# Moving the last token's row fetch from a GpSimd gather to 112 single-row transfers of the sync engine

### What is the reference?

```python
kv_scores, indices = _pk(x, Wq_pk, pk_keys)          # 8 heads x 16 chosen rows per token
offsets = jnp.arange(HEADS, dtype=indices.dtype) * NUM_KV
ind = indices + offsets[None, None, :, None]
k = jnp.einsum('bnhk,bnhkd->bnhd', kv_scores, keys_table[ind])
v = jnp.einsum('bnhk,bnhkd->bnhd', kv_scores, values_table[ind])
sim = jnp.einsum('bihd,bjhd->bhij', q, k)            # causal softmax and output follow
```

### Which lines change?

GpSimd no longer gathers for token 112: the seventh of the eight chunks shrinks from 11 gathers to 10, and there are 98 gathers an element. VectorE copies the row numbers of the last token to a small integer tile. The sync engine waits for them, loads 16 at a time into registers, and issues one 512-byte transfer for each of the 112 rows, into one of two homes that alternate between elements. TensorE waits for those rows before the last matmul of the last chunk, which now takes them in place of the gathered tile. Some small tiles move into space of weights that are spent, and one wait of VectorE ahead of the row numbers is on the sum of the element two before instead of on its gathers.

```diff
-CHUNKS = [14] * 4 + [11, 11, 11, 10]
+CHUNKS = [14] * 4 + [11, 11, 10, 10]
+LAST_ROWS = GP // 4
...
-        G = sb("G", [PAIRS, len(TILES), KV])
+        G = sb("G", [PAIRS, len(TILES) - 1, KV])
+        last_row = sb("last_row", [GP, 2, KV])
+        last_i = sb("last_i", [T, 2, GP], I32)
...
+            def patches(b, p):
+                sp.wait_ge(*text_v.at(b, "tokens"))
+                sp.wait_ge(*text_p.at(b, "stream"))
+                load(b + 2, p)
+
+            def last_token(b, p):
+                sp.wait_ge(*key_v.at(b, "last_rows"))
+                if not first(b, 2):
+                    sp.wait_ge(*sum_p.at(b - 2, f"c{len(CHUNKS) - 1}"))
+                sp.nop(nofuse=True)
+                for h in range(RH):
+                    sp.load(last_regs, last_i[T - 1:T, p, h * TOP:(h + 1) * TOP])
+                    for s in range(TOP):
+                        q = h * TOP + s
+                        row = sp.snap(last_regs[s], min_val=0, max_val=H * NK * NK - 1)
+                        sp.dma_start(last_row[q:q + 1, p, :],
+                                     table[bass.ds(row, 1), :]).then_inc(last_in[p][q // LAST_ROWS], 16)
...
-            with sp.Fori(0, B // 2 - 1) as i:
+            for b in range(2):
+                patches(b, b)
+                last_token(b, b)
+            with sp.Fori(1, B // 2 - 1) as i:
                 for p in range(2):
-                    sp.wait_ge(*text_v.at(i * 2 + p, "tokens"))
-                    sp.wait_ge(*text_p.at(i * 2 + p, "stream"))
-                    load(i * 2 + 2 + p, p)
+                    patches(i * 2 + p, p)
+                    last_token(i * 2 + p, p)
+            for b in range(B - 2, B):
+                last_token(b, b % 2)
...
                 v.wait_ge(*key_p.at(b, "rows_turn"))
                 if not first(b, 2):
-                    v.wait_ge(gathered[len(CHUNKS) - 1], (b - 1) * 16 * CHUNKS[-1])
+                    v.wait_ge(*sum_p.at(b - 2, f"c{len(CHUNKS) - 1}"))
                 v.tensor_copy(rows[:, p, :], mix_bank[:, 0:T]).then_inc(*key_v.of("rows"))
+                v.tensor_copy(last_i[96:T, p, :], vals[96:T, 0, 0:GP]).then_inc(*key_v.of("last_rows"))
                 v.wait_ge(*key_p.at(b, "wts_turn"))
-                if not first(b, 2):
-                    v.wait_ge(*sum_p.at(b - 2, f"c{len(CHUNKS) - 1}"))
...
+                    if c == len(CHUNKS) - 1:
+                        for i in range(GP // LAST_ROWS):
+                            t.wait_ge(last_in[p][i], (k + 1) * 16 * LAST_ROWS)
+                        t.nop(nofuse=True)
+                        o = (T - 1) % BANK_TOKENS * H
+                        ins = mm(head_bank[(T - 1) // BANK_TOKENS][:, o:o + H], last_row[:, p, :],
+                                 spread[0:GP, p, T - 1, :])
```

More of the change, by code:

```diff
@@ L185, in fused_embed_kernel @@
         rstd = sb("rstd", [128, NT])
[L186 to L189, removed]
         hn = sb("hn", [128, NT])
@@ L194, in fused_embed_kernel @@
         hT = sb("hT", [64, T])
-        nT = sb("nT", [64, 2, T])
         xpad = sb("xpad", [128, 2, TAPS - 1 + T])
@@ L212, in fused_embed_kernel @@
         h2T = sb("h2T", [64, 2, T])
-        n2T = sb("n2T", [64, T])
+        spent = [S(name) for name in ("wq_pk", "w_dt", "merge")]
+        nT = spent[0][:, 0:2 * T].rearrange("p (r t) -> p r t", r=2)
+        mcen, msq = spent[0][:, 2 * T:3 * T], spent[0][:, 3 * T:4 * T]
+        mrstd, n2T = spent[1][:, 0:T], spent[1][:, T:2 * T]
+        mlnv = spent[2][:, 0:T]
         left = sb("left", [T, 2 * H, NK])
@@ L303, in fused_embed_kernel @@
         gathered = [sem(f"gathered{c}") for c in range(len(CHUNKS))]
+        last_in = [[sem(f"last_in{p}{i}") for i in range(GP // LAST_ROWS)] for p in range(2)]
         out_sent = [sem(f"out_sent{p}") for p in range(2)]
@@ L339, in fused_embed_kernel @@
                                  "hit1", "pick1", "found1", "flat", "rows_f",
-                                 "wsum", "wrec", "wts", "rows", "spread"])
+                                 "wsum", "wrec", "wts", "rows", "last_rows", "spread"])
         sum_p = signal("sum_p", [f"c{c}" for c in range(len(CHUNKS))])
@@ L401, in _ @@
                 sp.dma_start(dense_tab[i * NK:(i + 1) * NK, :, :], own_rows[i]).then_inc(dense_in, 16)
-            with sp.Fori(0, B // 2 - 1) as i:
+            def patches(b, p):
[14 more added lines that the diff above has]
+                                     table[bass.ds(row, 1), :]).then_inc(last_in[p][q // LAST_ROWS], 16)
+            last_regs = [sp.alloc_register(f"last_reg{s}") for s in range(TOP)]
+            for b in range(2):
+                patches(b, b)
+                last_token(b, b)
+            with sp.Fori(1, B // 2 - 1) as i:
                 for p in range(2):
-                    sp.wait_ge(*text_v.at(i * 2 + p, "tokens"))
-                    sp.wait_ge(*text_p.at(i * 2 + p, "stream"))
-                    load(i * 2 + 2 + p, p)
+                    patches(i * 2 + p, p)
+                    last_token(i * 2 + p, p)
+            for b in range(B - 2, B):
+                last_token(b, b % 2)
         @block.gpsimd
@@ L1305, in dense, with add_rows @@
                         yield
-            def add_rows(b, p, chunks):
+            def add_rows(b, p, k, chunks):
                 for c in chunks:
@@ L1336, in sums_low @@
             def sums_low(b, p, k):
-                return add_rows(b, p, range(SPLIT))
+                return add_rows(b, p, k, range(SPLIT))
             def sums_high(b, p, k):
-                return add_rows(b, p, range(SPLIT, len(CHUNKS)))
+                return add_rows(b, p, k, range(SPLIT, len(CHUNKS)))
             def attend(b, p, k):
```

### Where does the old version spend its time?

One profiled execution on the slowest core, in us unless ns is written; L12 is line 12 of the kernel. 1 busy time (PEld: TensorE's weight loads), 2 busy tenths in 40 slices (PEclk: granted clock), 3 DMA queues, 4 the chain that ended last, 5 costly groups with the idle time before them and its releaser, 6 DMA issues.

```text
span 8157.2 us, 143645 instructions
## 1 busy us (share of the span) xinstructions
PE 6592.7 (81%) x42008; PEld 5898.4 (72%) x42008; DVE 6573.1 (81%) x23048; ACT 2629.4 (32%) x7114; POOL 6033.5 (74%) x6344
## 2 busy tenths in 40 slices
PE   5888888888888888888888888888888888888885
PEld 4777777777777777777777777777777777777774
DVE  5888888888888888888888888888887888888882
ACT  3333333332332333323323323333333233233230
POOL 1777777777777777777777777777777777777776
PEclk7667666667667666676676676676766766766766
DMA  1222222222222222222222222222222222222221
GB/s 42 54 55 56 55 55 56 54 55 56 55 55 55 55 55 55 55 56 54 55 55 55 55 56 55 55 55 55 55 54 55 55 55 55 56 54 55 55 53 46
DMA packets 233706, 444.10 MB, mean 54 GB/s; under 512 B 118976, under 2 KB 131264, under 8 KB 232640
## 3 DMA queue, kind: packets, MB, share of 16 engines
q0 software_dynamic: 202752, 415.64, 19.5%
q1 hardware_dynamic: 22784, 16.10, 0.9%
q10 hardware_dynamic: 7296, 1.85, 0.1%
HBM read 431.33 MB, written 1.85 MB: 53 GB/s over the span
## 4 chain that ended last, share of the span: by engine, by line
POOL 67%; issue 22%; DVE 5%; PE 4%; ACT 1%; POOLq 0%; DMA 0%; DVEq 0%; SPq 0%; ACTq 0%
POOL G L431 67%; PE head_bank L1074 1%; PE row_bank L1074 1%; PE text_bank L1074 1%; PE wide_bank L1074 1%; DVE state L569 1%; PE hidden_bank L1074 0%; PE mix_bank L1074 0%; DVE dt L598 0%; DVE topi L657 0%; DVE left L645 0%; DVE topi L658 0%; DVE dense_w L809 0%; DVE state L732 0%; DVE state L728 0%
## 5 line engine op out<-in xcount | busy, mean ns | idle before, releaser
L431 POOL DMA_INDIRECT G<-table,rows x6336 | 6024.0, 951 | 2079.2 <-issue 1928.5
L1074 PE MATMUL head_bank<-spread,G 128*128 128x128 f32 x12672 | 1929.3, 320 | 243.3 <-DMA G<-table,rows 243.3
L1074 PEld LDWEIGHTS head_bank<-spread,G 128*128 128x128 f32 x12672 | 1863.6, 235 | 267.0 <-issue 265.2
L1074 PE MATMUL row_bank<-bc_parts,own_row 128*128 128x113 bf16 x4096 | 538.7, 292 | 377.7 <-DVE state L579 280.6
L1074 PEld LDWEIGHTS row_bank<-bc_parts,own_row 128*128 128x128 bf16 x4096 | 365.1, 135 | 543.9 <-DVE state L579 371.4
L1074 PE MATMUL text_bank<-hid,wide 128*128 128x77 f32 x2048 | 401.3, 357 | 349.1 <-ACT hid L911 349.1
L1074 PEld LDWEIGHTS text_bank<-hid,wide 128*128 128x128 f32 x2048 | 355.4, 262 | 396.1 <-ACT hid L911 395.9
L1074 PE MATMUL head_bank<-dense_w,dense_tab 128*128 128x113 f32 x4096 | 613.0, 324 | 0.4 <-issue 0.4
L1074 PEld LDWEIGHTS head_bank<-dense_w,dense_tab 128*128 128x128 f32 x4096 | 609.3, 241 | 1.2 <-issue 1.2
L865 ACT ACTIVATE sq<-cen 128x77 f32<-128x77 f32 x320 | 86.7, 271 | 1585.4 <-DVE cen L499 1581.7
L809 DVE SCALAR_TENSOR_TENSOR dense_w<-row_bank,e1T 128x226 f32<-128x226 f32 x1024 | 396.5, 387 | 131.2 <-PE row_bank L1074 129.4
(11 more groups left out here) (231 smaller groups left out, 12889.8 us busy)
## 6 DMA issues: line engine op xcount, KB each, us to landing
G<-table,rows POOLq DMA_INDIRECT x6336
xin<-patches SPq DMA_DIRECT2D x64, 108.0 KB
wide<-wide_w SPq DMA_DIRECT2D x1, 3761.0 KB, 13.3
tok_i<-tokens SPq DMA_DIRECT2D x64, 38.5 KB
dense_tab<-table SPq DMA_DIRECT2D x2, 1024.0 KB, 21.6
fused<-res ACTq DMA_DIRECT2D x64, 28.2 KB
slim<-slim_w SPq DMA_DIRECT2D x1, 528.5 KB, 15.4
```

The source lines that it names most:

```text
L431: g.indirect_dma_start(out=G[:, j, :], out_offset=None, in_=table, in_offset=bass.IndirectOffsetOnAxis(ap=rows[:, p, t:t + 1], axis=0)).th ...
L1074: return t.matmul(o, lhsT, rhs, start=start, stop=stop)
```

### How fast was the old version?

| quantity | value |
|---|---|
| median time of three runs | 8161.18 us |
| profiled execution: time / span | 8159.01 us / 8157.2 us |
| GpSimd busy | 6033.5 us (74%), 6336 gathers |
| VectorE busy | 6573.1 us (81%) |
| TensorE matmul busy | 6592.7 us (81%), granted clock 0.682 |
| ScalarE busy | 2629.4 us (32%) |
| software DMA queue (gathers) | 415.64 MB, 19.5% of the DMA engines' span |
| chain of waits that ended last | GpSimd 67%, "issue" 22%, VectorE 5%, TensorE 4% |

### What was expected?

The prediction took GpSimd's gather issue rate as the bound: 8161.2 - 80.4 = 8080.8 us, plus 4 us for edges and small collisions, giving 8085 us, between 8072 and 8125 us.

### Did it help?

Run time stayed within half a per cent, down by 0.29%.

The changed kernel takes 8136.11 us, the median of eight runs (8130.33 to 8146.95), beside 8162.16 us for the kernel before on the same chip: a ratio of 0.9971, 95% interval 0.9962 to 0.9979. It gains 26 us, a third of the 80 us that were forecast, and lies outside the range. The profiled execution took 8130.33 us.

A forecast was written before the change was run, and what follows sets the result against it.

The forecast's parts named there:

- The prediction's sum: GpSimd's gather issue: 99 x 1.2555 us make an element 124.3 us; one gather fewer gives 123.0 us, removing 80.4 us overall.
- The fear: Sync engine: a single-row transfer addressed from a register costs over 1.10 us; at 1.2555 us the time is about 9205 us.
- the sync engine's time: Sync engine, each turn: 112 row transfers at 0.51 us take 57 us of 123 us, leaving 66 us for seven register loads.
- The room of the other engines: TensorE waits 2.9 us a turn for gathered rows, more room than the 1.26 us taken away.
- The step that failed: VectorE's copy and TensorE's four waits cost a few tenths of a microsecond a turn, covered by slack; matmuls stay 99.

### Why the prediction missed

The prediction's sum began with GpSimd: 99 gathers at 1.2555 us set the time of a turn (one of the 64 elements), and one fewer in each is 80.4 us. That was right, and it is shown: with the gather left out and nothing put in its place the kernel took 8080.9 us, against a worked-out 8080.8 us.

The fear, that 112 single-row transfers would hold up the sync engine, was rightly kept small: with the transfers and their waits taken out the kernel was no faster (8144.9 us, beside 8136.1 us for the whole change), and among TensorE's waits there is none for these rows. That the sync engine's time came out as estimated is partly luck. Two old transfers that start 0.51 us apart gave 57 us a turn, with the register loads left unpriced; in the trace a row takes less, 16 of them 6.6 us, and the seven loads take 1.26 us each, in all about 57 us.

The room of the other engines was about right for the kernel before. TensorE waited 2.9 us a turn for gathered rows, and this was taken as the room; with eight gathers an element left out the kernel before had a turn of 121.8 us instead of 124.4 us, a room of 2.6 us.

The step that failed is the next one: that the change's own additions would "cost a few tenths of a microsecond a turn, which this slack covers, and the matmuls stay 99 an element". They cost 2.1 us a turn. With only 91 gathers an element, where GpSimd sets nothing, the changed kernel took 8112 us and the kernel before 7985 us. The number of matmuls was counted, but not where they stand. Two things went unread:

- The gathers are summed in eight chunks. The change shrinks the seventh, which TensorE sums before the dense units, and puts the last token's matmul into the eighth, which it sums between them. The dense units are the steps in which TensorE and VectorE compute the weights of the dense head and wait for each other. One matmul of 0.57 us moved from a place with slack onto the loop of these two engines.
- VectorE's new copy of the last token's row numbers stands between the row numbers for GpSimd and the weights that VectorE lays out for TensorE's sums, and makes that step 0.55 us instead of 0.21, right after VectorE had stood idle for 3.7 us.

Both delays together also changed where in the turn TensorE has its full clock. The granted clock from 14 to 20 us of a turn, where the dense units begin, was 0.57 in the mean in the changed kernel and 0.67 with both delays mended (each with 91 gathers an element), and 14 small matmuls that nobody touched took 0.64 us a turn longer. This clock share is as large as each delay. Every record of the granted clock in these traces is 0.50 or 1.00, and a value between is a mean over a stretch. The Trainium skill's page "TensorE: Matmul & The Clock Gate", section "What's actually happening", has these two states and says that the engine's recent activity chooses between them; the two levels are in the trace, and what chooses was tested by no run here.

The main cause of the measured outcome is thus that the two additions lengthen the loop of VectorE and TensorE to 123.9 us a turn, above the 98 x 1.2555 = 123.0 us that GpSimd now needs. GpSimd then waits for row numbers, 60 us over the run. The proof is in both directions. The changed kernel with only the chunks put back, so that the last token's matmul takes the place of another, took 8078.8 us; with only the copy moved into the idle time it took 8091.6 us. Each mend brings the loop down to GpSimd's pace, or nearly. The kernel before with the gather left out and the copy alone added took 8079.5 us, for the same reason: one delay stays hidden under the gathers. With the copy added and the matmul moved as in the change it took 8160.1 us.

But for one run, told below, the turns fit a simple maximum: a turn lasts as long as the slower of GpSimd's 123.0 us and the loop. From the first row-number copy to the last, the mean turn of the profiled executions is 123.0 us with the gather left out alone and 122.8 us with the chunks put back; it is 123.8 us in the changed kernel, and 123.7 us in the changed kernel with seven more gathers left out, where the loop alone sets it. The whole times fit less well: these last two took 8136 and 8112 us. In the profiled executions most of the difference lies behind the last row-number copy, where 154.9 and 142.7 us remain.

Open remains why the kernel before with the two additions is 24 us slower than the changed kernel itself, which has them as well (8160 and 8136 us). In the profiled executions it has 28 turns of over 124.5 us, where the changed kernel has 19, and nearly all others of both lie between 122.6 and 124.1 us; what sets how often the long turn comes is not shown. How much of the lower clock comes from which delay wasn't separated either.

### What carries over to other kernels?

When a bound is taken down by 1%, ask what the next loop needs with the change's own additions on it, not what it needed before; leaving out a few more units of the bounding work, on the kernel before and on the changed one, gives both floors. Count not only how many instructions a change moves, but on which side of a hand-off between two engines they end up: here one matmul of 0.57 us and one copy of 0.21 us cost some 10 us and nothing when each was there alone, and together two thirds of the gain of 80 us. An instruction that feeds a side engine belongs into a wait that is already there.

### What was not expected of the hardware?

Loading 16 row numbers from on-chip memory into registers took the sync engine 1160 to 1440 ns, median 1257 ns. The Trainium skill's page "DMA: Bandwidth & Descriptors", section "Latency and other measured facts", has a floor of about 600 ns for such a load; here it is twice that. In one turn 112 rows, the first load apart, took 55.54 us, 0.50 us a row, of which about 0.41 us is the row itself, against 1.2555 us for a gather of 128 rows.

The length of a turn jumps in an unchanged program. The same instructions took 122.7 us in one turn and 119.8 us in the next of the kernel with both parts mended and 91 gathers, with a granted clock of 0.68 and 0.69 and TensorE busy 102.2 and 100.8 us. And the two additions, 0.24 and 0.57 us by their own rows, made the mean turn 2.1 us longer. What decides which turn is a long one no run here shows.
